# Who makes the mask blocks: a different share for ScalarE, and a fused compare on VectorE

## What was changed

In batches 0 to 39 ScalarE makes 3, 3, 3, 2 blocks in turn (before: 3, 2); from batch 40 on it is 3, 2 as before. ScalarE's order of work puts its masks six batches ahead in place of four, and with it the copies `uv_hi` and `uv_mid` two batches later in its own order; GpSimd's order stays. Where VectorE has a block of its own, one `scalar_tensor_tensor` compares and multiplies with the adjacency's bytes, ahead of the waits for the other engines, and the AND behind covers the other three blocks. TensorE waits for that block by a semaphore of its own.

```diff
-ON_ACT = (3, 2)
+UNITS_MADE = 40
+ON_ACT = (3, 3, 3, 2)
+ON_ACT_LAST = (3, 2)
-LEAD = 4
+LEAD = 6
+POOL_LEAD = 4
...
         HI_AT = {at + 1 + LEAD - 2: n for at, n in MAKE.items()}
         MID_AT = {at + 1 + LEAD: n for at, n in MAKE.items()}
-        CMP = [BJ - ON_ACT[n % len(ON_ACT)] for n in range(SLOTS)]
+        CMP = [BJ - (ON_ACT[n % 4] if n < UNITS_MADE else ON_ACT_LAST[n % 2]) for n in range(SLOTS)]
+        OWN = [n for n in range(SLOTS) if CMP[n] > 1]
...
             def masks(n):
 
                 h, b = n // NB, n % NB
+                others = BJ
+                if CMP[n] > 1:
+                    others = BJ - 1
+                    if n >= RING:
+                        dve.wait_ge(batch_done, n - RING + 1)
+                    dve.wait_ge(s1_in[h % S1_RING], 16 * (h // S1_RING + 1))
+                    nc.vector.scalar_tensor_tensor(mask[:, n % RING, others, :].bitcast(U8), s1_bc[:, h % S1_RING, :],
+                                                   s2_neg[:, BJ * b + others, h:h + 1], adj[:, BJ * b + others, :].bitcast(U8),
+                                                   ALU.is_gt, ALU.mult).then_inc(cmp_ready, 1)
                 dve.wait_ge(relu_ready, n + 1)
-                for k in range(BJ - CMP[n] + 1, BJ):
-                    nc.vector.tensor_scalar(mask[:, n % RING, k, :].bitcast(U8), s1_bc[:, h % S1_RING, :],
-                                            s2_neg[:, BJ * b + k, h:h + 1], float(ONE8),
-                                            ALU.is_gt, ALU.mult).then_inc(cmp_ready, 1)
-                if CMP[n] > 1:
-                    dve.wait_ge(cmp_ready, sum(CMP[:n + 1]) - (n + 1))
                 dve.wait_ge(cmp_pool, n + 1)
-                m = V32(mask[:, n % RING])
-                nc.vector.tensor_tensor(m, m, V32(adj[:, BJ * b:BJ * (b + 1), :]), ALU.bitwise_and).then_inc(mask_ready, 1)
+                m = V32(mask[:, n % RING, 0:others])
+                nc.vector.tensor_tensor(m, m, V32(adj[:, BJ * b:BJ * b + others, :]), ALU.bitwise_and).then_inc(mask_ready, 1)
...
-                if n >= LEAD:
-                    own_block(n - LEAD)
-            for n in range(UPH - LEAD, SLOTS):
+                if n >= POOL_LEAD:
+                    own_block(n - POOL_LEAD)
+            for n in range(UPH - POOL_LEAD, SLOTS):
                 own_block(n)
...
                 pe.wait_ge(mask_ready, n + 1)
+                if n in OWN:
+                    pe.wait_ge(cmp_ready, OWN.index(n) + 1)
```

## The computation

```python
def gnn(x, adj, W_seq, a1, a2, W_out, b_out):          # N = 2048, H = 16 heads, DH = 32
    seq = (x @ W_seq).reshape(N, H, DH)
    scores = score1[:, :, None] + score2[:, None, :]    # seq.a1, seq.a2 per head
    scores = leaky_relu(scores, 0.2) + (1.0 - adj) * -65500.0
    hidden = einsum('hij,jhd->ihd', softmax(scores), seq).reshape(N, 512)
    return elu(hidden @ W_out + b_out)
x = x + gnn(layernorm(x), adj, ...)
x = x + ffn(layernorm(x), Wg, W1, W2, W3)               # 8 experts, top 2, silu(h1) * h2
```

## Where the time went without the edit

| | |
|---|---|
| time, median of 3 (us) | 379.42 (379.0 to 379.82) |
| the profiled execution: its own time / span of its slowest core (us) | 379.34 / 377.6 |
| TensorE matmul busy | 346.6 us, 92% |
| VectorE busy | 317.5 us, 84% |
| ScalarE busy | 257.9 us, 68% |
| GpSimd busy | 128.8 us, 34% |
| chain of waits that ended last, by engine | PE 37%, DVE 25%, DMA 13%, POOL 12%, ACT 3% |

### Its profile

One profiled execution on the slowest core, in us unless ns is written; L12 is line 12 of the kernel. 1 busy time (PEld: TensorE's weight loads), 2 busy tenths in 40 slices (PEclk: granted clock), 3 DMA queues, 4 the chain that ended last, 5 costly groups with the idle time before them and its releaser, 6 DMA issues.

```text
span 377.6 us, 6181 instructions; the slowest of 8 cores (370.3 to 377.6 us)
## 1 busy us (share of the span) xinstructions
PE 346.6 (92%) x2190; PEld 285.7 (76%) x2190; DVE 317.5 (84%) x553; ACT 257.9 (68%) x477; POOL 128.8 (34%) x115
## 2 busy tenths in 40 slices
PE   7999999959899779999768899999999999999993
PEld 7997799958889558885434678778888888888782
DVE  2787389998999999889958798889899998989752
ACT  1725276867888689998058367867887878878740
POOL 1341122799956769999210920000000000000000
PEclk9988999989999989999969999999999999999999
DMA  6966400002003015850462479997999999999801
GB/s 159 300 122 36 43 3 0 2 0 16 16 15 26 6 17 110 249 156 0 124 211 84 167 227 321 316 305 240 288 325 316 319 319 309 321 303 324 281 1 62
DMA packets 18134, 60.79 MB, mean 161 GB/s; under 512 B 4257, under 2 KB 6321, under 8 KB 18098
## 3 DMA queue, kind: packets, MB, share of 16 engines
q1 hardware_dynamic: 15986, 59.81, 53.0%
q0 software_dynamic: 2112, 0.52, 2.6%
HBM read 61.36 MB, written 0.54 MB: 164 GB/s over the span
## 4 chain that ended last, share of the span: by engine, by line
PE 37%; DVE 25%; DMA 13%; POOL 12%; issue 8%; ACT 3%; SPq 1%; DVEq 0%; ACTq 0%; POOLq 0%
DMA w_raw<-ffn_w 10%; POOL mask L1053 9%; PE bank L1310 8%; PE bank L1312 7%; PE bank L1311 7%; DVE uvf L572 4%; DMA xall<-x 3%; DVE uvr L595 3%; DVE up_lo L670 3%; DVE mask L617 2%; POOL uv L1060 2%; DVE mask L610 2%; DVE oh L778 2%; ACT up_hi L1132 2%; PE bank L1586 1%
## 5 line engine op out<-in xcount | busy, mean ns | idle before, releaser
L1053 POOL TENSOR_SCALAR mask<-s_bc,s_neg 128x256 uint8<-128x256 f32 x64 | 83.0, 1312 | 14.8 <-PE bank L1368 14.7
L670 DVE TENSOR_TENSOR up_lo<-w_raw,up_hi 128x1024 fp32r<-128x1024 f32 x62 | 77.1, 1244 | 13.1 <-ACT up_hi L1132 12.7
L1132 ACT CAST up_hi<-w_raw 128x1024 fp32r<-128x1024 f32 x64 | 67.6, 1056 | 24.4 <-DMA w_raw<-ffn_w 23.9
L1116 ACT ACTIVATE mask<-s_bc,s_big 128x256 fp8e5<-128x256 f32 x160 | 66.7, 496 | 0.7 <-DMA s_bc<-s_rows 0.6
L1368 PE MATMUL bank<-uv,mask 128*128 128x198 bf16 x512 | 55.7, 255 | 10.6 <-DVE mask L617 5.7
L1368 PEld LDWEIGHTS bank<-uv,mask 128*128 128x128 fp8e5 x512 | 46.0, 100 | 22.6 <-issue 6.7
L1310 PE MATMUL bank<-up_hi,Xe_hi 128*128 128x512 f32 x128 | 51.4, 401 | 2.0 <-DVE Xe_lo L785 1.8
L1312 PE MATMUL bank<-up_hi,Xe_lo 128*128 128x512 f32 x128 | 50.3, 393 | 0.0
L1311 PE MATMUL bank<-up_lo,Xe_hi 128*128 128x512 f32 x128 | 50.3, 393 | 0.0
L1133 ACT CAST dn_hi<-w_raw 128x512 fp32r<-128x512 f32 x64 | 39.9, 624 | 0.0
L673 DVE TENSOR_TENSOR dn_lo<-w_raw,dn_hi 128x512 fp32r<-128x512 f32 x56 | 38.2, 683 | 0.0
(11 more groups left out here) (203 smaller groups left out, 701.6 us busy)
## 6 DMA issues: line engine op xcount, KB each, us to landing
w_raw<-ffn_w SPq DMA_DIRECT2D x64, 768.0 KB, 6.7
xall<-x SPq DMA_DIRECT2D x4, 512.0 KB, 8.2
xall<-x SPq DMA_DIRECT2D x2, 1024.0 KB, 15.7
s_bc<-s_rows SPq DMA_DIRECT2D x16, 128.0 KB, 4.5
w_seqT<-W_seqT SPq DMA_DIRECT2D x1, 1024.0 KB, 11.9
w_out<-W_out SPq DMA_DIRECT2D x1, 1024.0 KB
adj<-adjT POOLq DMA_DIRECT2D x4, 128.0 KB, 7.4
acc<-x SPq DMA_DIRECT2D x1, 512.0 KB
```

Of the source, the lines that this page charges most:

```text
L670: nc.vector.tensor_tensor(ul, raw_at(u)[:, 0:WUP], uh.bitcast(F32), ALU.subtract).then_inc(up_lo_ok, 1)
L1053: nc.gpsimd.tensor_scalar(mask[:, n % RING, k, :].bitcast(U8), s1_bc[:, h % S1_RING, :], s2_neg[:, BJ * b + k, h:h + 1], float(ONE8), ALU. ...
L1116: last = nc.scalar.activation(mask[:, n % RING, k, :], s1_bc[:, h % S1_RING, :], ACT.Relu, scale=BIG, bias=s2_big[:, BJ * b + k, h:h + 1], ...
L1132: nc.scalar.copy(uh, raw_at(u)[:, 0:WUP]).then_inc(up_hi_ok, 1)
```

## A guess before measuring

VectorE was taken to bound 86 to 141 us of the mask batches; 2.8 us of compares plus 0.4 us of fusion, about 3.2 us, less 0.2 us gave 3.0 us net: 376.4 us, range 374.8 to 379.0.

## Timing with the edit

Change in run time: -1.2%.

The kernel with the change ran at 0.9877 of the time before (95% interval 0.9846 to 0.9909): from 379.4 us to about 374.7 us. In the repeat on another chip the ratio was 0.9904 (0.9865 to 0.9944). The two intervals overlap; the gain is 3.5 to 4.7 us.

The account below looks back on a forecast made before the run.

Parts of the forecast that it names:

- the forecast gross sum: Attention mask batches, 86 to 141 us: VectorE loses about 2.8 us of compares and another 0.4 us by fusion, about 3.2 us.
- together about 3.2 us: VectorE's relief from 86 to 141 us: about 2.8 us in batches 5 to 25, 0.4 us in batches 7 to 27.
- 3.0 us net: Whole kernel: about 3.2 us from the mask batches less 0.2 us for losses, giving 376.4 us.
- for losses at the joints: Deduction of 0.2 us from the gain of about 3.2 us, leaving 3.0 us net.
- The compares that left: Batches 5, 9, 13, 17, 21 and 25: each compare leaves VectorE, about 6 x 0.47 = 2.8 us.
- The fusion: Batches 7, 11, ... 27: fused operation takes the compare's time, AND shrinks by 0.1 us at most; another 0.4 us in all.
- The second stretch keeps its length and begins earlier.: From 141 to 174 us: TensorE, ScalarE and GpSimd all busy, nothing that bounds removed; same length, beginning 3 us earlier.
- a cost paid from idle time: ScalarE's start six batches ahead, from 86 to 141 us, is paid from the 11.5 us it idles.
- The way to the other side: Behind 141 us ScalarE bounds, its later copies delay VectorE, eating the gain: 381 us; slower was given 0.13.
- The other half of that rival: Behind 141 us: ScalarE's later value-part copies make VectorE's next rest wait about 1 us for each of eight units.

## Afterwards

### Why the prediction was too small: right mechanism, right place, a short count

The forecast was 376.4 us, a gain of 3.0 us, within 374.8 to 379.0 us. The first measurement gave 4.7 us (374.7 us, just below that range), the repeat on another chip 3.5 us. The sum was short by 0.6 us in the mask stage, and a further microsecond of the first measurement has no known cause.

**The main cause, as predicted.** Between the first mask batch and TensorE's batch 28 VectorE's queue was full (53.08 of 55 us busy before) and its sums were what TensorE waited for, and the change takes compares out of that queue. From its first AND to its last `uvf` it took 50.8 us before and 47.6 us after, on all eight cores to within 0.2 us; the forecast gross sum for this was 3.2 us, the measured 3.2 us. With ScalarE's larger share alone it took 48.2 us; with the fusion alone 50.1 us; with the longer lead alone 50.9 us. So the gain is the compares that left VectorE, with a small part from the fusion.

**The step that was mis-sized: "together about 3.2 us", then "3.0 us net".** The compares were counted in batches 5, 9, 13, 17, 21 and 25, where the unit work ends. VectorE's hold on TensorE ends later, at the sums behind the masks of batch 29, for which TensorE's batch 28 waits; so the compare of batch 29 (about 0.4 us) counts too. From the first AND to those sums the kernel took 57.4 us before and 53.8 us after, 3.6 us less. The 0.2 us taken off "for losses at the joints" had no row behind it and did not occur. With both, the sum is 3.6 us, and the repeat's mean span over the eight cores fell by 3.7 us (372.7 to 369.0 us).

**What this does not explain.** With 3.6 us the sum gives 375.8 us, inside the range; the gain of the repeat is inside it, too. What put the first measurement below it is about one microsecond more than the mask stage got shorter, and no step of the forecast had that. Behind the last mask matmul the mean core took 191.9 us before and 191.3 us after, in one profiled execution each; over the eight profiles of this case it is 189.8 to 192.4 us, so 0.6 us of the difference may be there and are within the scatter. The cause stays open.

**The parts within the 3.2 us.** The compares that left were put at 2.8 us (six of 0.47 us); from start to next start these six hold the queue of the kernel before for 2.7 us, and the larger share alone took off 2.6 us. Its time fell by 0.2% only, since its slowest core gained 1.8 us and 0.9 us were lost outside the instructions, for a reason that stays open. The fusion was put at 0.4 us in six batches; alone, in twelve, it gave 0.7 us. Both sizes hold.

**"The second stretch keeps its length and begins earlier."** Right: from the sums behind batch 29 to the last AND it was 38.7 us before and 38.6 us after, with more activations for ScalarE in it: three of the ten (batches 29, 33 and 37), not the five that the forecast counted there. Its length is that of GpSimd's blocks, one behind the other, from batch 35 to batch 63: 34.4 us before, 34.5 us after. But it held thanks to the lead, which the forecast had only as a cost paid from idle time: with the lead put back to four, VectorE waited 2.2 to 4.1 us for ScalarE's masks there in place of 1.1 to 2.3 us, GpSimd's blocks took 35.0 us, and the stretch 39.1 us. So the lead is worth 0.5 us in this stretch, and only with the larger share; alone it gave nothing (ratio 1.0003). The times are too coarse to show these 0.5 us.

**The way to the other side: ScalarE becomes the bound behind 141 us.** It did not with this dose: the chain there runs through GpSimd. One dose further the gain was given back, though by another way: when ScalarE made three blocks in every one of the first 40 batches, VectorE reached the sums behind batch 29 after 51.8 us, 2.0 us earlier again, and the rest took 41.0 us, 2.4 us longer. VectorE waited 6.3 to 7.0 us for ScalarE's masks, but the chain ran through GpSimd's blocks: they began only 1.1 us earlier and took 35.9 us in place of 34.5 us. How far ScalarE's lateness was behind that is not shown. That kernel ran at 0.9946 of before, less of a gain than the change has (0.9904 on the same chip). The other half of that rival, VectorE's rest waiting for ScalarE's later copies in each unit, is in no list of waits.

### What to carry to other kernels

When work is taken from the engine that bounds a stretch, count it up to the last instruction that another engine waits for in that queue, not to the end of the work that fills it. Look up which engine bounds the next stretch, too. Here it is GpSimd, which neither gave nor received work: one step more of the same change reached that stretch 2.0 us earlier, and the stretch took 2.4 us longer. A long list of waits for one engine (6.8 us for ScalarE) names the bound only if the chain of waits goes through it. A part of a change that does nothing alone (the lead) may still keep what another part earned.

### What was not expected of the hardware

**A subtraction of VectorE took longer wherever GpSimd ran beside it.** GpSimd waited less for the ring after the change (5.2 us in place of 14.7 us) and its mask block took 1405 ns on average, before 1312 ns. On VectorE the subtraction for the low part, both inputs in SBUF, went from a median of 1266 ns to 1384 ns; the product `uvf`, which reads one input from PSUM, stayed at 678 ns. Before (core 5) and after (core 1):

```profile
L602 DVE TENSOR_TENSOR uv<-uvr x8: 1227/1266/1397, 92.8 to 136.6; 128x1024 bf16<-128x1024 f32 x8
```

```profile
L606 DVE TENSOR_TENSOR uv<-uvr x8: 1302/1384/1387, 91.3 to 132.7; 128x1024 bf16<-128x1024 f32 x8
```

The overlap tells them apart: on the eight cores of the kernel before, 32 of these 64 subtractions had no GpSimd operation beside them and took 1227 to 1229 ns, the other 32 took 1301 to 1397 ns; after the change all 64 overlap and take 1302 to 1391 ns. This comes with the share (1384 to 1386 ns with the share alone, 1265 to 1308 ns by core with the fusion alone, 1228 to 1267 ns with the lead alone). The Trainium skill, "SBUF — State Buffer", section "Who interferes with whom", says that a VectorE instruction with two SBUF inputs contends with a GpSimd instruction that reads SBUF, and that one with at most one SBUF input outside the two-port modes does not. The two rows above agree with both halves; but `uvr`, also a subtraction with both inputs in SBUF, took 1208 to 1220 ns in all 64 cases of the kernel before, 56 of them beside GpSimd (after the change 52 of 64 stay under 1230 ns, the rest take up to 1493 ns). There the page and the measurement differ, and the measurement decides. The section calls the shared ports an exclusive lock, and the page's "Summary: rules for kernel authors" says that the second to issue fully blocks until the first finishes; here the delay is 0.07 to 0.17 us beside GpSimd operations of 1.1 us and more, so in these rows the block is much shorter than the operation. At the start of the masks, beside GpSimd's 1.9 us subtraction, a `uvr` took 2.72 us where it otherwise takes 1.21 us, which is nearer to the page.

**The granted clock fell in some cores at the end of the masks, and cost 1.7 us there.** Windows of after, core 0 and then core 1:

```profile
165.00:170.00 5.00, 4.87 (x30) 2.62 (x28) 3.97 (x11) 4.96 (x12) 5.00 (x4) 1.00 0.00 0
170.00:175.00 5.00, 5.00 (x27) 2.90 (x28) 4.92 (x7) 2.85 (x4) 5.00 (x6) 1.00 0.00 0
```

```profile
125.00:135.00 10.00, 7.88 (x59) 5.89 (x58) 9.93 (x16) 10.00 (x21) 9.35 (x7) 0.83 0.04 13
165.00:170.00 5.00, 5.00 (x38) 3.38 (x36) 3.97 (x12) 5.00 (x12) 5.00 (x5) 1.00 0.00 0
170.00:175.00 5.00, 5.00 (x17) 2.37 (x16) 4.92 (x8) 3.70 (x6) 5.00 (x5) 0.66 0.00 0
```

0.66 is a stretch partly at 1.2 GHz, 1.00 one at 2.4 GHz. Core 0 runs 27 matmuls in the window, core 1 runs 17; the last mask matmul starts 4.5 us after the last AND in the one and 6.2 us after it in the other. In the 5 us before, TensorE was busy for 4.87 us in core 0 and for 5.00 us in core 1, with 30 and 38 matmuls, so its busy time there does not tell the two apart. Four of eight cores fell so after the change, two before, seven with the lead at four. The fall near 130 us had no such price: the cores without it (0, 4, 5) took 92.8 to 92.9 us from first to last AND, those with it 92.1 to 92.3 us. Why the latter are the quicker ones was not traced.
